# Chunked attention of a six-part decoder: the second batch's set-up units in four groups instead of three

## The chip, the cores and the metric

The kernel runs on the 8 cores of one Trainium2 chip. Each core computes two of the 16 batches, with the same program and no exchange between cores. The metric is the device time of the slowest core in microseconds (us). Engine names are those of the profile: PE is TensorE's matmuls, DVE VectorE, ACT ScalarE, POOL GpSimd, SP the engine that issues most DMAs.

## The reference, cut to what matters

Two decoder layers: self-attention, cross-attention and a feed-forward part, twice, each followed by a layer norm over the residual sum. The change lies in the second layer's self-attention ("chunked" in the kernel):

```python
qkv = jnp.einsum('bse,fe->bsf', x, W_qkv) + b_qkv
qkv = qkv.reshape(b, HEADS, -1, 3 * HEAD_DIM)      # b, 16, 256, 24
q, k, v = jnp.split(qkv, 3, axis=-1)
score = jnp.einsum('bhqd,bhkd->bhqk', q, k) / np.sqrt(HEAD_DIM)
weights = jax.nn.softmax(score, axis=-1)
context = jnp.einsum('bhqk,bhkd->bhqd', weights, v)
context = jnp.transpose(context, (0, 2, 1, 3)).reshape(b, -1, EMB)
out = jnp.einsum('bse,fe->bsf', context, W_out) + b_out
```

Each of the 16 heads has 256 queries and 256 keys of 8 numbers, and the reshape gives a head 16 tokens of the sequence, each cut into 16 pieces; this is why its queries, keys and values are made by many small matmuls.

## The kernel before

`decoder` runs five blocks one after the other: `attention8` as "rope", `wide_attention`, `attention8` as "chunked", `attention8` as "cross", and `experts`. Between blocks all engines meet. In a block every engine has its own program, in one order, and semaphores tie the engines to each other.

`attention8` runs over 2 batches (b) of 4 groups of heads (g), here called bodies b.g, 0.0 to 1.3. A body has 4 steps (`STEPS`). In each step PE makes a `scoresT` (L1041, waits until ACT has done an exponential two steps back) and ACT its exponential (L1142); in every second step PE makes a `weigh` (L1054). Between these stand the body's **units**, which `units` puts in order: the set-up units of the next batch (`made.setups[g]`, only while b is 0), the score chunks of a later group, the turned maxima, the end of the group before (`FG`, `EO`, `EW`, `EN`), and units of the next block ("beside": here cross attention's weights `W`, keys `K` at L479, values `V` at L484). `share` deals a body's units over its four steps. DVE goes through the units in nearly the same order (`delayed` moves the maxima one place forward).

The units that matter here, by their names in the code:

- `X`: PE turns x (L624), ACT copies it (L653).
- `Q0`, `Q1`, `K0`, `K1`: PE makes 32 small f32 matmuls each (64 in the trace's count, L637); DVE writes the whole and its high part (L747, L751); POOL subtracts and lays the rest out (L698 for a query unit, L694 for a key unit) and raises `op_ready`. After both query units SP spreads them with 4 DMAs (L603).
- `V0`, `V1`: the same matmuls (L637), then DVE (L738). `T0`, `T1`: PE turns the values (L643) and ACT copies them (L662).
- `A`: one chunk of scores (L819), reduced by DVE to maxima (L842). A group has 4, and after the fourth DVE writes the negated maxima (L850, L853). The chunks run two groups ahead: body 0.1 holds those of 0.3, body 0.2 those of 1.0.
- `MT`: PE turns the maxima (L828) and DVE adds them to the queries (L862). `FG`: PE turns a group's output (L1065), DVE divides it (L1228, L1231).

The first chunk of 1.0 waits in `scores_wait` (L605) for the spread queries and for all four `op_ready` of the second batch. The first `weigh` of the second batch waits for `T1`. The units that need a PSUM bank take three banks in turn, in program order (`BankPlan`), so that each waits until the third bank user before it has been read.

Of the kernel before, what the change touches and what calls it, by code (L numbers as in the profile page):

```python
# [534 lines left out]
def attention8_operands(k, c, kind, w, context=None):  # L535
# [229 lines left out]
    made = Named()  # L765
# [7 lines left out]
    if cross:  # L773
        keys, v = [[("K", g, i) for i in range(4)] for g in range(NG)], [("V", i) for i in range(4)]
        made.setups = [[("X",), ("Q", 0)] + keys[0], [("Q", 1)] + keys[1], v[:2] + [("Q", 2)] + keys[2], v[2:] + [("Q", 3)] + keys[3]]
        made.last_values = ("V", 3)
    elif rope:
        made.setups = [[("X",), ("Q", 0), ("K", 0)], [("Q", 1), ("K", 1)], [("V",), ("Q", 2), ("K", 2)], [("Q", 3), ("K", 3)]]
        made.last_values = ("V",)
    else:  # L780
        made.setups = [[("X",), ("Q", 0), ("Q", 1), ("K", 0), ("K", 1)], [("V", 0), ("V", 1)], [("T", 0), ("T", 1)], []]
        made.last_values = ("T", 1)
    return made

# [1374 lines left out]
def decoder(nc, ins, out):  # L2159
    with ExitStack() as c:  # L2160
# [5 lines left out]

        wide, cross = of("wide"), of("cross")
        chunked = attention8_operands(k, c, "chunked", of("chunked"))
        chunked_rows = attention8_rows(k, c, "chunked", chunked)
        with ExitStack() as cw:  # L2170
            context = wide_context(k, cw, wide, ins["ctx"])
            operands = wide_operands(k, cw, wide, context, chunked)

            def load_context(act):
                context.load_weights(act)
                context.load(act, 0)

            turned = [("C", i) for i in range(4)]
            made = mixed([("K", p, i, 0) for p in range(4) for i in range(4)], [("V", half, t, 0) for half in range(2) for t in range(CKT)])
            made = [(-1, u) for u in [("W",)] + turned + made]  # L2180
            made[NEXT_CONTEXT_AT:NEXT_CONTEXT_AT] = [(0, u) for u in turned + [("Z",)]]
            with ExitStack() as cr:
                operands8 = attention8_operands(k, cr, "rope", of("rope"))
                attention8(k, "rope", of("rope"), operands8, attention8_rows(k, cr, "rope", operands8), beside=Beside(
                    "wide", made, operands, early=20, last=[(-1, ("X",))] + [(-1, ("Q", p)) for p in range(3)],
                    before_act=load_context, before_pool=operands.set_queries, after_sync=context.load_next))
            wide_attention(k, wide, operands, chunked, chunked_rows)

        context = cross_context(k, c, cross)
        made = [(-1, u) for u in [("W",)] + [("K", g, i) for g in range(2) for i in range(4)] + [("V", i) for i in range(4)]]  # L2190
        late = [("beside", (-1, ("K", g, i))) for g in range(2, NG) for i in range(4)]
        operands = attention8_operands(k, c, "cross", cross, context)
        cross_rows = attention8_rows(k, c, "cross", operands)
        x_turned, q = ("beside", (-1, ("X",))), [("beside", (-1, ("Q", g))) for g in range(NG)]
# [148 lines left out]
```

How the kernel before makes its waits and increments, by code:

```python
    def begin(pe, b, u):  # L225
        if due(no(b, u)):
            pe.wait_ge(freed(b, u), no(b, u))
# [1 line left out]
    def take(eng, b, u):  # L230
        eng.wait_ge(filled(b, u), no(b, u) + 1)
# [1 line left out]
    def after(eng, b, u):  # L234
        eng.wait_ge(freed(b, u), no(b, u) + 1)
# [47 lines left out]
    def pe_unit(pe, b, u):  # L284
        if u[0] == "W":
            return
        begin(pe, b, u)
        if u[0] == "C":
            if u[1] == 0:
                pe.wait_ge(c_ld, (b + 2) * 32)
            for i, t in enumerate(range(4 * u[1], min(4 * u[1] + 4, CKT))):
                last = nc.tensor.transpose(M(b, u)[:, i * 128:i * 128 + CKN[t]], ctx_in[0:CKN[t], t, :],
                                           k.ident[0:CKN[t], 0:CKN[t]])
        elif u[0] == "K":
            a, z = CCUTS[u[2]], CCUTS[u[2] + 1]
            if u[1] == 0:
                after(pe, b, ("C", u[2]))
                if b < 0:
                    pe.wait_ge(wl_ready, 1)
            for wp, cp in PARTS:
                last = nc.tensor.matmul(M(b, u)[:, 0:z - a], wkp[:, wp, u[1] * 128:u[1] * 128 + 128], k.cT[:, u[3], cp, a:z],
                                        start=(wp == cp), stop=(wp == 1), skip_group_check=True)
# [3 lines left out]
                after(pe, b, ("C", t // 4))  # L306
                if b < 0:
                    pe.wait_ge(wl_ready, 2)
            for wp, cp in PARTS:
# [4 lines left out]
    def act_unit(act, b, u):  # L314
        if u[0] == "W":
            act.wait_ge(w_ld, 32)
            for m, parts in ((wk, wkp), (wv, wvp)):
```

## Time and profile before

| | us |
|---|---|
| median of 3 runs | 862.93 (862.35 to 863.67) |
| the profiled execution, its own time | 864.03 |
| its span on the slowest core (core 6) | 862.2 |
| PE busy, share of the span | 736.4, 85% |
| DVE busy | 640.6, 74% |
| ACT busy | 483.3, 56% |
| POOL busy | 412.7, 48% |

The spans of the other cores lie between 852.7 and 859.6 us. The chunked block runs on core 6 from 524.05 us (its first `scoresT`) to about 589 us (cross attention's first maxima), 65 us of 862; bodies 0.0 to 0.3, the only ones that the change touches, take 524 to 561 us. A time in a row counts from the start of that core's span. "Idle before" is the time that an engine stood still ahead of an instruction, and the name behind the arrow is what ended it. The clock column is the granted TensorE clock, 1.00 being 2.4 GHz and 0.50 being 1.2 GHz.

### The profile page before, as it was taken

What the parts mean: (1) busy time and instruction counts of PE and PEld (TensorE: products, weight loads), DVE (VectorE), ACT (ScalarE), POOL (GpSimd) and SP (SyncE); (2) the same over time, 40 slices, a digit from 0 to 9 for tenths busy, and PEclk for the clock granted to TensorE, in tenths of its full rate; (3) what the DMA queues carried; (4) which work ended last, traced back from release to release, by engine and by line L of the source; (5) the groups of instructions that cost most, each with busy time, mean ns of one, the idle gap of its engine ahead of it and who ended that gap; (6) DMA issues with size and microseconds to landing.
All of it is one profiled execution on the core that took longest, in us unless ns stands there. A gap on an engine that the chain in (4) does not pass through costs nothing. (4 is left out here: it accounts for less than half of the span.)

```text
span 862.2 us, 16125 instructions; the slowest of 8 cores (852.7 to 862.2 us)
## 1 busy us (share of the span) xinstructions
PE 736.4 (85%) x5684; PEld 361.9 (42%) x5684; DVE 640.6 (74%) x1359; ACT 483.3 (56%) x910; POOL 412.7 (48%) x358
## 2 busy tenths in 40 slices
PE   1777875888888999999978996886799999999896
PEld 1433431344444555655545664442233333332443
DVE  2667867678888888788887777887887888881445
ACT  1235671345556666566654421663477777676785
POOL 4713350466666666576667682522432226300463
PEclk9979996899999999999999996998899999998899
DMA  6010104000000000000001001100010002000000
GB/s 183 10 41 7 32 1 113 1 20 20 20 20 20 21 20 21 20 20 21 20 2 29 12 15 39 26 2 13 2 33 29 29 29 72 28 2 1 1 1 13
DMA packets 20045, 21.69 MB, mean 25 GB/s; under 512 B 5076, under 2 KB 14038, under 8 KB 19966
## 3 DMA queue, kind: packets, MB, share of 16 engines
q1 hardware_dynamic: 18048, 18.81, 8.2%
q10 hardware_dynamic: 1918, 1.87, 0.8%
q8 instruction: 45, 0.74, 0.4%
q14 instruction: 34, 0.28, 0.1%
HBM read 12.27 MB, written 0.26 MB: 15 GB/s over the span
## 5 line engine op out<-in xcount | busy, mean ns | idle before, releaser
L1661 POOL TENSOR_TENSOR wide_acc<-wide_acc,exps 128x512 f32<-128x512 f32 (+1 forms) x164 | 209.8, 1279 | 88.3 <-ACT exps L1612 75.7
L1142 ACT ACTIVATE exps<-banks 128x512 f32<-128x512 f32 (+1 forms) x272 | 154.1, 597 | 91.0 <-PE banks L1041 89.1
L1612 ACT ACTIVATE exps<-banks 128x512 f32<-128x512 f32 (+1 forms) x208 | 122.2, 597 | 118.0 <-PE banks L1492 107.6
L1700 DVE TENSOR_REDUCE wide_mpart<-banks 128x1 f32<-128x400 f32 (+1 forms) x256 | 138.2, 571 | 47.5 <-PE banks L1470 35.9
L839 DVE TENSOR_REDUCE cross_mpart<-banks 128x1 f32<-128x400 f32 (+1 forms) x256 | 132.6, 568 | 28.3 <-PE banks L815 24.6
L1470 PE MATMUL banks<-keys,wide_Q 128*128 128x400 f16 (+1 forms) x256 | 84.9, 354 | 31.6 <-DVE wide_mpart L1700 23.1
L1504 PE MATMUL banks<-exps,values 128*64 128x256 f32 (+1 forms) x832 | 111.8, 393 | 0.0
L1491 PE MATMUL banks<-wide_Q,keys 128*128 128x256 f16 (+1 forms) x416 | 102.9, 275 | 0.7 <-DVEq L1719 0.7
L1492 PE MATMUL banks<-wide_Q,wide_whole 128*128 128x256 f16 (+1 forms) x416 | 102.6, 275 | 0.0
L329 ACT ACTIVATE keys<-banks 64x512 f16<-64x512 f32 (+1 forms) x128 | 64.0, 500 | 46.6 <-PE banks L301 45.4
L815 PE MATMUL banks<-keys,queries_apart 128*128 128x400 f16 (+1 forms) x256 | 79.7, 348 | 8.2 <-DVE cross_mpart L839 5.9
L1041 PE MATMUL banks<-queries_apart,keys 128*128 128x512 f16 (+1 forms) x208 | 79.8, 392 | 6.0 <-ACT exps L1142 2.3
L353 DVE TENSOR_TENSOR keys<-banks,keys 64x512 f16<-64x512 f32 (+1 forms) x128 | 73.4, 574 | 13.7 <-ACTq L330 9.8
L504 POOL TENSOR_TENSOR keys<-cross_raw,cross_hi 128x512 f16<-128x512 f32 (+1 forms) x32 | 30.2, 946 | 97.2 <-ACT cross_hi L497 97.0
L1054 PE MATMUL banks<-exps,values 128*32 128x256 f32 (+1 forms) x832 | 68.6, 403 | 0.0
L1504 PEld LDWEIGHTS banks<-exps,values 128*64 128x64 f32 (+1 forms) x832 | 51.5, 137 | 36.7 <-issue 18.7
L1470 PEld LDWEIGHTS banks<-keys,wide_Q 128*128 128x128 f16 x256 | 23.5, 98 | 85.7 <-DVE wide_mpart L1700 57.1
L310 PE MATMUL banks<-wide_wv_parts,contextT 128*128 128x512 f16 (+1 forms) x156 | 43.5, 390 | 9.8 <-DVEq L1234 3.3
L1491 PEld LDWEIGHTS banks<-wide_Q,keys 128*128 128x128 f16 (+1 forms) x416 | 41.4, 100 | 19.0 <-ACT exps L1612 3.5
L815 PEld LDWEIGHTS banks<-keys,queries_apart 128*128 128x128 f16 x256 | 22.8, 99 | 60.9 <-DVE cross_mpart L839 46.3
L1492 PEld LDWEIGHTS banks<-wide_Q,wide_whole 128*128 128x128 f16 (+1 forms) x416 | 41.5, 100 | 16.1 <-issue 0.5
L333 ACT ACTIVATE values<-banks 128x512 f32<-128x512 f32 (+1 forms) x52 | 30.9, 595 | 27.7 <-PE banks L310 27.4
(243 smaller groups left out, 1132.3 us busy)
## 6 DMA issues: line engine op xcount, KB each, us to landing
wide_whole<-keys SPq DMA_DIRECT2D x32, 200.1 KB, 3.1
moe_whole<-in_moe_w SPq DMA_DIRECT2D x16, 256.0 KB, 3.1
wide_whole<-in_ctx ACTq DMA_DIRECT2D x1, 768.0 KB
wide_whole<-in_ctx SPq DMA_DIRECT2D x1, 768.0 KB
wide_whole<-in_wide_wk ACTq DMA_DIRECT2D x1, 512.0 KB, 6.2
wide_whole<-in_wide_wv ACTq DMA_DIRECT2D x1, 512.0 KB, 7.6
queries_apart<-room SPq DMA_DIRECT2D x32, 16.0 KB, 1.8
room<-in_wide_wq SPq DMA_DIRECT2D x1, 512.0 KB, 3.3
```

Source lines behind the costliest of these rows:

```text
L353: nc.vector.tensor_tensor(K1[o, u[1] % 4, i, a:z], M(b, u)[r, 0:z - a], K1[r, u[1] % 4, i, a:z], ALU.subtract)
L815: last = nc.tensor.matmul(out[:, 0:z - a], QZ[:, par, 4 * g + j, t * 128:t * 128 + 128], KO[:, par, g, a:z], start=True, stop=True, skip_g ...
L839: nc.vector.tensor_reduce(mpart[:, t, j, part:part + 1], k.ps[:, score_banks[ch % AB], 0:cuts[part + 1] - cuts[part]], AX.X, ALU.max).then ...
L1041: nc.tensor.matmul(psB[0:kn[kt], i], KO[:, par, g, kt * 128:kt * 128 + kn[kt]], QZ[:, par, 4 * g + 2 * i:4 * g + 2 * i + 2, :], start=True ...
L1142: nc.scalar.activation(P[0:kn[kt], (g * STEPS + s) % 8].rearrange("p j q -> p (j q)"), psB[0:kn[kt], s % 2], ACT.Exp, scale=SCALE).then_in ...
L1470: nc.tensor.matmul(k.ps[:, SCORE_BANKS[ch % AB], 0:z - a], Q1[:, p % 4, i, t * 128:t * 128 + 128], K1[:, p % 4, i, a:z], start=True, stop= ...
L1491: nc.tensor.matmul(out, K1[:, p % 4, i, ks], Q1[:, p % 4, i, :], start=True, stop=False, skip_group_check=True)
L1492: last = nc.tensor.matmul(out, K2[:, p % 2, i, ks], Q2[:, p % 4, i, :], start=False, stop=True, skip_group_check=True)
L1504: last = nc.tensor.matmul(psO[i * DQ:(i + 1) * DQ, 0:S], V[0:kn[t], t, (2 * p + i) * DQ:(2 * p + i + 1) * DQ], P[0:kn[t], (p * KT + t) % 8 ...
L1612: nc.scalar.activation(P[0:kn[t], (p * KT + t) % 8].rearrange("k i q -> k (i q)"), psB[0:kn[t], (p * KT + t) % 2], ACT.Exp, scale=SCALE).t ...
L1661: nc.gpsimd.tensor_tensor(out[0:kn[t]], out[0:kn[t]], exps_of(p, t)[0:kn[t]], ALU.add).then_inc(p_summed, 1)
L1700: nc.vector.tensor_reduce(mpart[:, t, 1 - i, part:part + 1], k.ps[:, SCORE_BANKS[ch % AB], 0:cuts[part + 1] - cuts[part]], AX.X, ALU.max). ...
```

## The change

```diff
     else:
-        made.setups = [[("X",), ("Q", 0), ("Q", 1), ("K", 0), ("K", 1)], [("V", 0), ("V", 1)], [("T", 0), ("T", 1)], []]
+        made.setups = [[("X",), ("Q", 0), ("Q", 1)], [("K", 0), ("K", 1)], [("V", 0), ("V", 1)], [("T", 0), ("T", 1)]]
         made.last_values = ("T", 1)
```

The four lists are the set-up units of bodies 0.0 to 0.3. The first batch's set-up, which lies in `wide_attention`, takes the lists end to end and so keeps its order. Every engine has the same instructions as before. In bodies 0.0 to 0.3 PE's order becomes (| parts the steps, c stands for a unit of cross attention, A20 is the first of four chunks two groups ahead):

```
body  before                                         after
0.0   A10 A11 A12 | A13 MT0 cW A20 | X A21 Q0 Q1     A10 A11 A12 | A13 A20 MT0 | cW A21 X
      | A22 K0 A23 K1                                | A22 Q0 A23 Q1
0.1   cK A20 | MT1 A21 | V0 A22 | FG1 A23 V1         cK A20 | MT1 A21 | K0 A22 | FG1 A23 K1
0.2   cK A20 | MT2 A21 T0 | cK A22 | FG2 A23 T1      cK A20 | MT2 A21 V0 | cK A22 | FG2 A23 V1
0.3   cK A20 | A21 MT3 | cK A22 | A23 FG3            cK A20 | MT3 A21 T0 | cK A22 | FG3 A23 T1
```

DVE, from the end of body 0.0 to the first chunk of 1.0 (the L842 that follows the last row of each piece). Before, the key units (`chunked_bk`) come first and the value units (`chunked_bv`) last:

```order
L747 TENSOR_TENSOR room<-banks,chunked_bk 128x512
L751 SCALAR_TENSOR_TENSOR room<-banks,chunked_lo,chunked_bk_low 128x512
L747 TENSOR_TENSOR room<-banks,chunked_bk 128x512
L751 SCALAR_TENSOR_TENSOR room<-banks,chunked_lo,chunked_bk_low 128x512
L842 TENSOR_REDUCE chunked_mfull<-banks 128x2 x2
L862 TENSOR_TENSOR queries_apart<-banks,queries_apart 32x256 x4
L842 TENSOR_REDUCE chunked_mfull<-banks 128x2
L738 TENSOR_TENSOR room<-banks,chunked_bv 128x8x64
L842 TENSOR_REDUCE chunked_mfull<-banks 128x2
```

DVE after the change, the same stretch:

```order
L842 TENSOR_REDUCE chunked_mfull<-banks 128x2 x2
L862 TENSOR_TENSOR queries_apart<-banks,queries_apart 32x256 x4
L842 TENSOR_REDUCE chunked_mfull<-banks 128x2
L747 TENSOR_TENSOR room<-banks,chunked_bk 128x512
L751 SCALAR_TENSOR_TENSOR room<-banks,chunked_lo,chunked_bk_low 128x512
L842 TENSOR_REDUCE chunked_mfull<-banks 128x2
L850 SCALAR_TENSOR_TENSOR minus_max<-chunked_mfull,zero 128x8
L853 SCALAR_TENSOR_TENSOR minus_max<-chunked_mfull,minus_max 128x8
L1228 RECIPROCAL chunked_rsum<-banks 128x8
L1231 TENSOR_TENSOR chunked_O<-banks,chunked_rsum 128x32 x2
L747 TENSOR_TENSOR room<-banks,chunked_bk 128x512
L751 SCALAR_TENSOR_TENSOR room<-banks,chunked_lo,chunked_bk_low 128x512
```

`K1` is now DVE's last piece of work ahead of the first chunk of 1.0, where `V1` was before.

PE from the end of body 0.1 into body 0.2; the L637 is `V1` before, and the second L819 is the first chunk of 1.0:

```order
L1065 MATMUL banks<-identity,chunked_oT 128x128 x2
L819 MATMUL banks<-room,queries_apart 128x256 x2
L637 MATMUL banks<-room 32x64 x32
L1041 MATMUL banks<-queries_apart,room 128x512
L479 MATMUL banks<-contextT,cross_wk_parts 128x512 x3
L819 MATMUL banks<-room,queries_apart 128x256 x2
L1041 MATMUL banks<-queries_apart,room 128x512
L1054 MATMUL banks<-exps,room 32x256 x4
L828 MATMUL banks<-identity,minus_max 128x128 x2
L819 MATMUL banks<-room,queries_apart 128x256 x2
L643 MATMUL banks<-identity,room 128x128 x4
L1041 MATMUL banks<-queries_apart,room 128x512
```

PE after the change, the same stretch; the first L637 is now `K1`, the second `V0`:

```order
L1065 MATMUL banks<-identity,chunked_oT 128x128 x2
L819 MATMUL banks<-room,queries_apart 128x256 x2
L637 MATMUL banks<-room 32x64 x32
L1041 MATMUL banks<-queries_apart,room 128x512
L479 MATMUL banks<-contextT,cross_wk_parts 128x512 x3
L819 MATMUL banks<-room,queries_apart 128x256 x2
L1041 MATMUL banks<-queries_apart,room 128x512
L1054 MATMUL banks<-exps,room 32x256 x4
L828 MATMUL banks<-identity,minus_max 128x128 x2
L819 MATMUL banks<-room,queries_apart 128x256 x2
L637 MATMUL banks<-room 32x64 x32
L1041 MATMUL banks<-queries_apart,room 128x512
```

`K1` stands one `scoresT` and one cross key unit ahead of the chunk that needs it, and `V0` stands where `T0` (L643) was. On POOL the first of cross attention's key units (L504) moves from behind the two L694 to ahead of them. SP's order is the same.

## Rows read from the trace of the kernel before

**Rows 1.** Spans and granted clock of the cores: the slowest.
```profile
core 6: 862.2 us, clock 0.951
```

**Rows 2.** The page, part 1: busy time, share of the span, instructions.
```profile
PE 736.4 (85%) x5684; PEld 361.9 (42%) x5684; DVE 640.6 (74%) x1359; ACT 483.3 (56%) x910; POOL 412.7 (48%) x358
```

**Rows 3.** Windows of core 6: busy by engine, clock, DMA share, GB/s.
```profile
540.00:545.00 5.00, 2.25 (x30) 0.95 (x32) 3.34 (x8) 2.72 (x6) 4.44 (x3) 0.99 0.08 16
...
550.00:555.00 5.00, 4.93 (x51) 2.28 (x40) 4.25 (x14) 4.43 (x9) 1.16 (x1) 1.00 0.11 34
```

**Rows 4.** Timeline of PE, core 6: start, length, instruction, idle before and releaser.
```profile
524.05 0.59 PE L1041 MATMUL banks<-queries_apart,room 128*128 128x512 f16 x1 [2.22 <-PEq L1433]
...
544.78 1.86 PE L637 MATMUL banks<-room 128*32 128x64 f32 x64 [1.82 <-DVE room L751]
...
549.06 1.10 PE L637 MATMUL banks<-room 128*32 128x64 f32 x64
550.10 0.39 PE L1041 MATMUL banks<-queries_apart,room 128*128 128x512 f16 x1
...
550.97 0.38 PE L819 MATMUL banks<-room,queries_apart 128*128 128x256 f16 x2
...
560.98 0.39 PE L1041 MATMUL banks<-queries_apart,room 128*128 128x512 f16 x1 [0.58 <-DVEq L864]
```

**Rows 5.** Timeline of DVE, core 6.
```profile
529.66 0.69 DVE L842 TENSOR_REDUCE chunked_mfull<-banks 128x2 f32<-128x512 f32 x1 [0.98 <-PE banks L819]
...
533.35 0.69 DVE L842 TENSOR_REDUCE chunked_mfull<-banks 128x2 f32<-128x512 f32 x1
535.95 0.69 DVE L842 TENSOR_REDUCE chunked_mfull<-banks 128x2 f32<-128x512 f32 x1 [1.90 <-PE banks L819]
...
543.38 0.69 DVE L747 TENSOR_TENSOR room<-banks,chunked_bk 128x512 f32<-128x512 f32 x1 [1.27 <-POOLq L700]
543.99 0.74 DVE L751 SCALAR_TENSOR_TENSOR room<-banks,chunked_lo,chunked_bk_low 128x512 f16<-128x512 f32 x1
544.93 1.29 DVE L842 TENSOR_REDUCE chunked_mfull<-banks 128x2 f32<-128x512 f32 x2 [0.20 <-issue]
546.14 1.18 DVE L862 TENSOR_TENSOR queries_apart<-banks,queries_apart 32x256 f16<-32x256 f16 x4
547.44 0.69 DVE L842 TENSOR_REDUCE chunked_mfull<-banks 128x2 f32<-128x512 f32 x1
...
549.33 0.69 DVE L842 TENSOR_REDUCE chunked_mfull<-banks 128x2 f32<-128x512 f32 x1
...
550.50 0.20 DVE L1228 RECIPROCAL chunked_rsum<-banks 128x8 f32<-128x8 f32 x1
...
551.18 1.03 DVE L738 TENSOR_TENSOR room<-banks,chunked_bv 128x512 f32<-128x512 f32 x1
552.41 1.29 DVE L842 TENSOR_REDUCE chunked_mfull<-banks 128x2 f32<-128x512 f32 x2 [0.20 <-issue]
...
589.23 1.05 DVE L839 TENSOR_REDUCE cross_mpart<-banks 128x1 f32<-128x400 f32 x2
```

**Rows 6.** Timelines of SP and POOL, core 6: queries spread, last key unit.
```profile
543.25 2.81 SPq L603 DMA_DIRECT2D queries_apart<-room  x4
...
545.97 2.41 POOL L694 TENSOR_TENSOR room<-room 128x512 f16<-128x512 f32 x1 [0.18 <-issue]
```

**Rows 7.** Windows of one microsecond, core 6, columns as in rows 3.
```profile
545.00:546.00 1.00, 1.00 (x51) 1.00 (x45) 1.00 (x2) 0.00 (x0) 0.82 (x2) 0.50 0.34 66
...
589.00:590.00 1.00, 0.15 (x1) 0.10 (x1) 0.92 (x5) 0.00 (x0) 0.60 (x1) 0.65 0.14 33
...
596.00:597.00 1.00, 1.00 (x6) 0.57 (x5) 0.71 (x2) 0.41 (x1) 0.97 (x1) 0.94 0.00 0
```

**Rows 8.** Timeline of core 0: first scoresT, cross attention's first maxima.
```profile
525.71 0.59 PE L1041 MATMUL banks<-queries_apart,room 128*128 128x512 f16 x1 [2.55 <-PEq L1433]
...
589.71 2.97 DVE L839 TENSOR_REDUCE cross_mpart<-banks 128x1 f32<-128x400 f32 x6
```

## The prediction

> **What bounds the kernel now.** I first read the spans of the cores [rows 1]: core 6 ends last, at 862.2 us, and its profile is the one on the page. The profiled execution took 864.03 us, 1.8 us more than that span and 1.1 us more than the median of 862.93. All sums below are differences on core 6 in that execution; I add them to the median. Part 1 of the page [rows 2] shows PE busy for 85% and DVE for 74% of the span: neither is the bound everywhere, so the stretch that the change touches has to be read for itself. That stretch is bodies 0.0 to 0.3 of the chunked block, from 524.05 us to the first `scoresT` of body 1.0 at 560.98 [rows 4].
>
> It falls into two halves. In the windows [rows 3], PE is busy for 2.25 of 5 us at 540 to 545, in bodies 0.0 and 0.1, and for 4.93 of 5 at 550 to 555, in body 0.2, with DVE at 4.25. So the first half is held up by waits, and the second is full on PE and nearly full on DVE. The timelines name the waits of the first half. DVE waits 1.90 us at 535.95, because the chunk that it wants stands behind `Q0` and `Q1` on PE, and 1.27 us at 543.38, where `K1` wants a buffer that POOL has to release [rows 5]; PE waits 1.82 us at 544.78 until `K1` has left its bank [rows 4]. The change moves work from the half that waits into the half that is full. The question is what the first half gains by it, and whether the second has room.
>
> **Part 1: what bodies 0.0 and 0.1 gain.** After the change DVE should never wait there, so its work can be added up. Prices, from start to next start [rows 5]: two chunks' maxima 1.21 (544.93 to 546.14), one 0.60; a fourth chunk with the negated maxima 1.17 (549.33 to 550.50); `MT` 1.30 (546.14 to 547.44); a query or key unit 1.55 (543.38 to 544.93), 1.35 to the end of its second instruction; `FG` 0.68 (550.50 to 551.18); a value unit 1.23 (551.18 to 552.41).
>
> The start: before, the chunk's maxima at 529.66 come after an idle 0.98, then `MT0` and the cut of cross attention's weights, and the next maxima at 533.35, 3.69 us later. Now A20 stands ahead of `MT0` on both engines. Its maxima fill the idle 0.98, and A21 takes the place of the row at 529.66. On PE it stands one `scoresT` further back, which at the low clock is 0.43 us, so it comes at 530.09 and A22 at 533.78. From there: A22 0.60, A23 with the negated maxima 1.17, `Q0` and `Q1` 3.10, A20 and A21 1.21, `MT1` 1.30, A22 0.60, `K0` 1.55, A23 1.17, `FG1` 0.68, `K1` 1.35 with 0.1 for its drain: 12.8 us, so `K1` is written at 546.6.
>
> Then comes the wait that the change creates. The next PE chunk, the first of group 1.0, needs all key units through POOL. POOL takes 2.41 us for one [rows 6]. Before, the last one began at 545.97 and ended at 548.4, while PE still had `V1` and other units to do, and the chunk went at 550.97 without a wait. Now it can begin at 546.75 and ends at 549.2, so the chunk goes at 549.4. Queued behind it on PE is all of body 0.2, and DVE and ACT wait for PE. PE's last work ahead of it is one `scoresT` and the cross key unit, which waits for `K0`'s bank (read by 543.2) and ends at about 544.1. So PE stands still for some 5.3 us, where `V0` and `V1` would have filled 2.1 of them. Still, 549.4 is **1.6 us earlier** than 550.97. Bounds: if DVE's chain meets a wait that I missed, the gain can go down to 0; if the 1.35 us and drains overlap better, it is 2.2. I take 1.6.
>
> The query side does not decide: `Q1` is written at 538.7, POOL ends it at about 542.3, and SP then issues 4 DMAs, 2.81 us before [rows 6], to 545.1. For their landing 4 us are left; before, from 546.06 to the chunk at 550.97, it had 4.9 without a wait.
>
> **Part 2: what bodies 0.2 and 0.3 have to take.** From the chunk at 550.97 to the `scoresT` at 560.98 PE took 10.0 us, of which 0.58 were a wait for `MT3` [rows 4]. `MT3` now stands a chunk earlier, so this wait should go: **-0.6**. `T0` and `T1` only move from body 0.2 to 0.3, inside the stretch: 0. `V0` and `V1` come in: 1.04 us each (549.06 to 550.10) [rows 4], **+2.1**. DVE takes 2 x 1.23 more, but its floor stays below PE's: 549.9 + 8.5 + 2.5 - 0.6 = 560.3 against 549.4 + 9.4 + 2.1 = 560.9.
>
> New waits inside: `V1` takes the bank that `V0` used, and `T0` follows `V1` by only seven PE entries, while DVE writes `V1` last in body 0.2; `FG3` takes `MT3`'s bank. Neither wait is in the trace before. From below it is 0, from above 1.5 (`T0` has to await a whole value unit and its drain). By the order of DVE's work I expect PE to stand 0.7: **+0.7**.
>
> **Part 3: the clock.** In the stretch before, the granted clock is 1.2 GHz at 545 to 546 [rows 7]: it fell after PE had been busy for 2.25 of 5 us [rows 3], and `V0` took 1.86 us where `V1` at 2.4 GHz took 1.10 [rows 4]. What that costs, core 0 shows, where the fall did not come: from its first `scoresT` to cross attention's first maxima it takes 64.0 us [rows 8], core 6 65.2 [rows 4, 5]. So one such stretch costs 1.2 us. After a longer wait the low clock lasts longer: it falls at 589 to 590 after PE had stood still, and is back at 596 to 597 [rows 7], over 7 us of matmuls that could cost half of that, 3.6. Now the fall at 545 should go (its cost is in the 550.97, so Part 1 has it), and one should come in the new 5.3 us gap, with body 0.2 behind it, which is full on PE. Bounds 0 and 3.6; I take 1.5, near the row that has a measured price, a little above since the gap is longer: **+1.5**.
>
> The Trainium skill (TensorE: Matmul & The Clock Gate, What's actually happening) advises, for a model of a kernel's time, not to fit the number of slow matmuls, since the ramp is below 1% of a typical span. Here the whole effect in dispute is 0.3% of the span, and the row of the clock above bears on it; by the page's rule the clock term would be left out and the sum would be 0.6.
>
> **The sum.** -1.6 - 0.6 + 2.1 + 0.7 + 1.5 = **+2.1 us**. Batch 1's bodies are the same instructions in the same order on PE and DVE, both nearly full, so a later start of body 1.0 should be carried to the block's end and, since engines meet there, to the end of the program. Forecast: 862.93 + 2.1 = **865.0 us**. What a measurement can tell from no change is 0.2%, 1.7 us, so this is just over.
>
> **Rivals.**
> - **The clock costs nothing or little.** PE's clock falls only as `V0` and `V1` begin, or the matmuls at the low clock hide under DVE, which has 7 to 8 us of its own work in body 0.2. Then the sum is +0.6: 863.5, within 0.2%. Core 0, where no fall came at the same gap before, speaks for it; the gap, now three times as long, speaks against it. Chance 0.22. The rule of the Trainium skill named above would lead here.
> - **The clock stays low for as long as at 590.** Sum 0.6 + 3.6 = 4.2: 867.1. PE was busy for 0.15 us in the window of that fall [rows 7], and in the new gap it is busy for none. It decides if PE is the bound through bodies 0.2 and 0.3. Chance 0.16.
> - **Faster: the second half has room.** The lead of 1.6 is kept and the wait on `MT3` goes, and `V0` and `V1` fit into PE time that is free because DVE and not PE is the bound there. Its point: DVE's 2.5 us more must hide too, which needs idle time on DVE, and the row at 550 to 555 shows 0.75 of 5 us. Then -1.6 - 0.6 + 0.4 = -1.8: 861.1. Chance 0.08.
> - **The lag is taken up later.** Batch 1's end has waits on both engines; if it ends by something that does not shift, the time stays at about 863. I see no transfer that it waits for. Chance 0.12.
> - The change doing nothing is excluded: the order of all four engines differs.
>
> **How the numbers follow.** Forecast 0.42, long low clock 0.16: slower 0.58. Clock hidden 0.22 and taken up later 0.12: within 0.2% 0.34. Faster 0.08. The range from 862.0 to 867.6 leaves out most of the faster case and the tail of the long low clock, under 0.2 together; the terms' own bounds (gain 0 to 2.2, waits 0 to 1.5) lie within it.
>
> **What would show it.** In the changed kernel's timeline of PE, the first chunk of group 1.0 should follow an idle time of about 5 us, ended by POOL's key unit, at 25.3 us after the block's first `scoresT` (26.9 before). `K1` on DVE should have no wait ahead of it. The clock should read 0.50 for some microseconds behind the gap, with value units of 1.8 us, and 1.00 before it. The first `scoresT` of body 1.0 should come 39.0 us after the first, 36.9 before. Wrong it would be if the gap is under 3 us, if `V0` runs at 1.10 us, or if the block's length (65.2) does not grow with body 1.0's start.

## The result and the profile after

The changed kernel takes 867.4 us (median), against 862.93 before. The ratio is 1.0048, with a 95% interval of 1.0036 to 1.0061, so the change costs 3.1 to 5.3 us, about 4.1. The forecast was 2.1. Every time given here is the median of all executions of a kernel, while ratios and intervals leave out those executions in which the cores of a die ran visibly slower at a lower clock. The profiled execution took 866.48 us (864.03 before), and its slowest core is now core 2. From the spans of the cores and part 1 of the page, changed kernel, to be read against [rows 1, 2]:

```profile
core 2: 864.7 us, clock 0.947
...
PE 735.8 (85%) x5684; PEld 359.0 (42%) x5684; DVE 641.8 (74%) x1359; ACT 483.3 (56%) x910; POOL 412.2 (48%) x358
```

The instructions are as many as before, and no engine is busier by more than 1.2 us. So the time went into waits and, as the windows below show, into the clock.

Timeline of PE, changed kernel, core 2, from the block's first `scoresT` to that of body 1.0; it answers to [rows 4]:

```profile
522.84 0.58 PE L1041 MATMUL banks<-queries_apart,room 128*128 128x512 f16 x1 [2.42 <-PEq L1433]
...
539.94 1.10 PE L637 MATMUL banks<-room 128*32 128x64 f32 x64
540.97 0.39 PE L1041 MATMUL banks<-queries_apart,room 128*128 128x512 f16 x1
542.00 0.82 PE L479 MATMUL banks<-contextT,cross_wk_parts 128*128 128x512 f16 x3 [0.63 <-DVE room L751]
549.08 0.59 PE L819 MATMUL banks<-room,queries_apart 128*128 128x256 f16 x2 [6.26 <-issue]
...
551.78 1.94 PE L637 MATMUL banks<-room 128*32 128x64 f32 x64
...
556.98 1.10 PE L637 MATMUL banks<-room 128*32 128x64 f32 x64 [0.47 <-DVE room L738]
...
560.12 0.63 PE L643 MATMUL banks<-identity,room 128*128 128x128 f32 x4 [0.19 <-DVEq L742]
...
563.60 0.38 PE L1041 MATMUL banks<-queries_apart,room 128*128 128x512 f16 x1
```

To be seen: the `K1` unit runs at 539.94 on PE, and the first chunk of group 1.0 follows at 549.08 after 6.26 us in which PE stood still. The profile puts that wait down to nothing ("issue"); what ends just ahead of it is POOL's key unit, below. Then `V0` takes 1.94 us, `V1` and `T0` wait 0.47 and 0.19, and body 1.0 starts at 563.60. From the first `scoresT` the chunk comes at +26.24 us (+26.92 before), body 1.0 at +40.76 (+36.93 before, so 3.8 later now).

DVE, changed kernel, core 2; it answers to [rows 5]:

```profile
533.88 0.19 DVE L850 SCALAR_TENSOR_TENSOR minus_max<-chunked_mfull,zero 128x8 f16<-128x8 f32 x1
...
542.08 0.69 DVE L842 TENSOR_REDUCE chunked_mfull<-banks 128x2 f32<-128x512 f32 x1
542.87 1.32 DVE L850 SCALAR_TENSOR_TENSOR minus_max<-chunked_mfull,zero 128x8 f16<-128x8 f32 x1
544.28 0.19 DVE L853 SCALAR_TENSOR_TENSOR minus_max<-chunked_mfull,minus_max 128x8 f16<-128x8 f32 x1
544.37 0.20 DVE L1228 RECIPROCAL chunked_rsum<-banks 128x8 f32<-128x8 f32 x1
...
545.12 0.69 DVE L747 TENSOR_TENSOR room<-banks,chunked_bk 128x512 f32<-128x512 f32 x1 [0.19 <-issue]
545.73 0.74 DVE L751 SCALAR_TENSOR_TENSOR room<-banks,chunked_lo,chunked_bk_low 128x512 f16<-128x512 f32 x1
549.77 0.69 DVE L842 TENSOR_REDUCE chunked_mfull<-banks 128x2 f32<-128x512 f32 x1 [3.30 <-PE banks L819]
551.89 0.69 DVE L842 TENSOR_REDUCE chunked_mfull<-banks 128x2 f32<-128x512 f32 x1 [1.43 <-PE banks L819]
...
555.18 0.69 DVE L842 TENSOR_REDUCE chunked_mfull<-banks 128x2 f32<-128x512 f32 x1 [1.50 <-PE banks L819]
```

POOL, changed kernel, core 2; it answers to [rows 6]:

```profile
541.15 1.15 POOL L504 TENSOR_TENSOR keys<-cross_raw,cross_hi 128x512 f16<-128x512 f32 x1 [0.28 <-issue]
542.26 2.35 POOL L694 TENSOR_TENSOR room<-room 128x512 f16<-128x512 f32 x1
546.60 2.33 POOL L694 TENSOR_TENSOR room<-room 128x512 f16<-128x512 f32 x1 [1.98 <-DVEq L754]
```

Read the two together. DVE's wait of 1.27 us ahead of `K1` is gone, `K1` is written at 546.47, POOL works on it from 546.60 to 548.93, and PE's chunk starts 0.15 us later. But the tiny instruction that negates the maxima (L850, 8 numbers a partition) takes 1.32 us at 542.87, where it took 0.19 at 533.88, and POOL's instruction of 2.35 us lies beside it. DVE has nothing to do from 546.47 on and waits 3.30 us through the gap; behind the gap, in body 0.2, it waits for PE twice more, 1.43 + 1.50 = 2.93 us, so PE is the bound there. Windows of one microsecond, changed kernel, core 2, columns as in [rows 3]:

```profile
543.00:544.00 1.00, 0.00 (x0) 0.00 (x0) 1.00 (x1) 1.00 (x2) 1.00 (x1) 0.96 0.49 95
544.00:545.00 1.00, 0.00 (x0) 0.00 (x0) 0.77 (x5) 0.21 (x1) 0.61 (x1) 0.50 0.54 102
...
553.00:554.00 1.00, 1.00 (x29) 0.61 (x22) 0.65 (x3) 0.00 (x0) 0.00 (x0) 0.50 0.00 0
554.00:555.00 1.00, 1.00 (x7) 0.54 (x5) 0.00 (x0) 0.64 (x2) 0.00 (x0) 0.92 0.00 0
```

The clock falls to 1.2 GHz inside the gap and is back only at about 554, after 5 us of matmuls. Before, on core 6, it was low from 545 to about 548.2, a little over 3 us: through `V0` and the three groups of matmuls behind it. Two more windows before, core 6, of the kind in [rows 7]:

```profile
547.00:548.00 1.00, 1.00 (x10) 0.20 (x8) 0.87 (x3) 0.35 (x1) 1.00 (x1) 0.50 0.10 18
548.00:549.00 1.00, 1.00 (x12) 0.36 (x4) 0.97 (x2) 0.25 (x1) 0.82 (x2) 0.83 0.00 0
```

All eight cores of the changed kernel show the same as core 2: gap 5.48 to 6.26 us, `V0` 1.94 us, body 1.0 at +40.3 to +41.2, the block 68.5 to 69.6 us long. Before, six cores had 65.1 to 65.3, and cores 0 and 4, without the fall at 545, 64.0 and 63.8. In three cores of the changed kernel (1, 5, 7) the clock also falls once earlier, behind a wait of 1.5 us ahead of `MT1`, and `K0` takes 1.79 to 1.94 us there.

### The profile page after: what moved, and what is told of

It is laid out like the page before. It is cut to its first block and busy times, and to the rows that moved or that the text cites. A ratio compares the mean times of both kernels' runs of the same rounds, so it can differ in the third digit from the quotient of the medians.

```text
span 864.7 us, 16125 instructions; the slowest of 8 cores (859.5 to 864.7 us)
## 1 busy us (share of the span) xinstructions
PE 735.8 (85%) x5684; PEld 359.0 (42%) x5684; DVE 641.8 (74%) x1359; ACT 483.3 (56%) x910; POOL 412.2 (48%) x358
## 5 line engine op out<-in xcount | busy, mean ns | idle before, releaser
L839 DVE TENSOR_REDUCE cross_mpart<-banks 128x1 f32<-128x400 f32 (+1 forms) x256 | 132.7, 569 | 28.1 <-PE banks L815 24.4
L504 POOL TENSOR_TENSOR keys<-cross_raw,cross_hi 128x512 f16<-128x512 f32 (+1 forms) x32 | 30.1, 944 | 100.6 <-ACT cross_hi L497 100.1
L1054 PE MATMUL banks<-exps,values 128*32 128x256 f32 (+1 forms) x832 | 68.5, 402 | 0.0
L1504 PEld LDWEIGHTS banks<-exps,values 128*64 128x64 f32 (+1 forms) x832 | 51.4, 137 | 36.7 <-issue 18.7
L815 PEld LDWEIGHTS banks<-keys,queries_apart 128*128 128x128 f16 x256 | 22.9, 99 | 60.5 <-DVE cross_mpart L839 46.0
```

The costliest lines, as they stand in the source:

```text
L815: last = nc.tensor.matmul(out[:, 0:z - a], QZ[:, par, 4 * g + j, t * 128:t * 128 + 128], KO[:, par, g, a:z], start=True, stop=True, skip_g ...
L839: nc.vector.tensor_reduce(mpart[:, t, j, part:part + 1], k.ps[:, score_banks[ch % AB], 0:cuts[part + 1] - cuts[part]], AX.X, ALU.max).then ...
L1504: last = nc.tensor.matmul(psO[i * DQ:(i + 1) * DQ, 0:S], V[0:kn[t], t, (2 * p + i) * DQ:(2 * p + i + 1) * DQ], P[0:kn[t], (p * KT + t) % 8 ...
```

## The experiments

My theory after the result: the loss is the gap, which puts `V0` and `V1` behind it instead of into it, with the clock that falls in it. Rivals: keys behind the body's first chunks are bad as such; the split of work as such; the clock is a symptom. All ratios are to the kernel before, timed on the same chip, with 95% intervals; one thousandth is 0.86 us. Positions are counted from the block's first `scoresT`, over all eight cores. Every kernel computes the whole result.

### e1: values back beside the keys

```diff
-made.setups = [[X, Q0, Q1], [K0, K1], [V0, V1], [T0, T1]]
+made.setups = [[X, Q0, Q1], [K0, K1, V0, V1], [T0, T1], []]
```

> Half of the change: key units in body 0.1, but the value units stay in 0.1 behind them and the turns in 0.2 as before. Theory (the gap): the cost of the change is the wait of the first chunk of group 1.0 for the last key unit through POOL, about 7 us in which PE has nothing because no value units stand there, and the low clock that follows. Here V0 and V1 (2.1 us on PE, 2.5 on DVE) lie in that gap, so it should be under 1.5 us, no fall of the clock, and the time 862.0 to 863.5, not above before. Rival (late keys cost as such, since DVE and POOL get them later whatever stands behind): slower by 1.5 us or more, 864.5 to 866.

Measured: 861.31 us, ratio 0.9981 (0.9964 to 0.9997). The chunk comes at +24.0 to +24.9, after a gap of 1.3 to 2.2 us. In seven cores (gap up to 1.84 us) the clock stays at 1.00 behind it; in core 6 (gap 2.17 us) it falls, and that core's block is the longest. Body 1.0 comes at +34.4 to +36.3, the block is 62.8 to 64.5. PE, core 1, PE, core 6, and DVE's second half of `K1`, core 1:

```profile
546.04 0.39 PE L1041 MATMUL banks<-queries_apart,room 128*128 128x512 f16 x1
546.27 0.81 PE L479 MATMUL banks<-contextT,cross_wk_parts 128*128 128x512 f16 x3
548.92 0.38 PE L819 MATMUL banks<-room,queries_apart 128*128 128x256 f16 x2 [1.83 <-issue]
...
547.98 0.61 PE L819 MATMUL banks<-room,queries_apart 128*128 128x256 f16 x2 [2.17 <-DMA queries_apart<-room]
...
544.22 0.74 DVE L751 SCALAR_TENSOR_TENSOR room<-banks,chunked_lo,chunked_bk_low 128x512 f16<-128x512 f32 x1
```

The key units lie in body 0.1 as in the changed kernel, and the kernel is the fastest of all, so their place in that body is not the harm. But `K1` is not as late as in the changed kernel: with four units to deal out, it stands further forward, and DVE's second instruction for it starts at +19.9 (above), against +22.9 in the changed kernel (545.73, core 2) and +19.9 before [rows 5]. So e1 does not test a late `K1`; e10 below does. In two cores (2 and 6) the releaser is the DMA that spreads the queries: in this order the query side, which the prediction rightly left aside for the changed kernel, comes last there.

### e2: values late, keys where they were

```diff
+made.setups = [[X, Q0, Q1, K0, K1], [], [V0, V1], [T0, T1]]
```

> The other half: keys in body 0.0 as before, body 0.1 without set-up units, values in 0.2 and turns in 0.3 as in the changed kernel. Theory (the gap): POOL is done with the keys long before the first chunk of group 1.0, which should come 1.5 to 2.5 us earlier than before; V0 and V1 give 2.1 us back in body 0.2; time 862.4 to 863.9. Rival (crowding: the second half is full on PE and DVE, and V0 and V1 there cost their 2.1 us and new bank waits whatever happened ahead of it): 864.5 to 866.5.

Measured: 862.34 us, 1.0004 (0.9991 to 1.0018). There is no gap at the chunk. It comes at +24.2 to +26.3, on average 1.0 us earlier than before, where I had expected 1.5 to 2.5. But the emptied body 0.1 has a wait of its own: in every core PE stands 3.1 us ahead of a chunk there, and the clock falls in this wait or just behind it. PE, core 1:

```profile
544.91 0.61 PE L819 MATMUL banks<-room,queries_apart 128*128 128x256 f16 x2 [3.12 <-DVE chunked_mfull L842]
```

From the chunk to body 1.0 it takes 12.3 to 13.1 us, where it was 10.0 [rows 4]; the 12.3 is core 5, where the clock was back at 1.00 by the chunk, and in the others part of the rest is the low clock. So `V0` and `V1` behind the chunk cost 2 us or more there. Body 1.0 comes at +36.7 to +39.4 and the block is 64.9 to 67.6 long, on average 1.6 us longer than before, while the time shows no loss; the interval of about 1.2 us either way leaves room for some of that, and the rest stays open. The changed kernel reaches body 1.0 another 2.5 us later on average: 0.7 of it at the chunk, the rest behind it.

### e3, e10, e11: other splits

```diff
+e3_keys_split:  [[X, Q0, Q1, K0], [K1, V0], [V1, T0], [T1]]
+e10_split_kept: [[X, Q0, Q1, K0], [K1, V0, V1], [T0, T1], []]
+e11_late_v1:    [[X, Q0, Q1], [K0, K1, V0], [V1, T0], [T1]]
```

> Four groups cut otherwise: X Q0 Q1 K0 | K1 V0 | V1 T0 | T1. Same instructions. K1 is first of body 0.1's set-up, V0 stands between it and the first chunk of group 1.0, and Q0, Q1, K0 have a score chunk between each two, so that DVE's wait of 1.9 us behind Q0 and Q1 should go. Theory: no gap over 1 us at the chunk, chunk 1.5 us earlier than before, one value unit more in body 0.2: time 861 to 863. Rival (four groups are worse however cut, since the second half is full): 864 or more.

> X Q0 Q1 K0 | K1 V0 V1 | T0 T1 | none: the first two groups as in e3, with both value units in body 0.1 and the turns in 0.2 as in the kernel before. Theory: in e3 the early part gains and V1 in body 0.2 gives it back (from the chunk to body 1.0 it takes 11 to 12.3 us there, 10.0 before); here the chunk comes at about 24.6 us and body 1.0 at 34.6 to 35.2, 860.5 to 862. Rival: the units dropped from 0.2 make body 0.1 longer by as much, 862.5 or more.

> X Q0 Q1 | K0 K1 V0 | V1 T0 | T1: e1 with V1 moved on into body 0.2 and T1 into 0.3. Between e1 (V units 2 and 3 ahead of the chunk) and the changed kernel (none). Theory: one value unit stands in the gap; the gap at the chunk is about 2 us longer than e1's 1.3 to 1.8, short enough for the clock to hold in part of the cores, and 1.0 us of V1 is added behind: 862.5 to 864.5, between e1 and the changed kernel. Rival (cost only with the clock's fall): like e1, 861 to 862.

Measured, e3: 864.03 us, 1.0017 (0.9997 to 1.0037), gap 1.8 in all cores, `V1` 1.58 to 1.94 in half of them, block 64.3 to 65.7. Gap and time are above what I expected, and the time is at the rival's bound; a miss.

e10: 862.81 us, 1.0000 (0.9983 to 1.0017), no gap at the chunk, block 64.5. The chunk comes at +25.6 to +25.8 and body 1.0 at +36.2 to +36.3, later than expected, and there is no gain; a miss. Its fall lies elsewhere: in every core PE waits 2.4 us ahead of `MT1` in body 0.1, and `K1` takes 1.93 or 1.94 us. PE and DVE, core 3:

```profile
539.30 0.27 PE L828 MATMUL banks<-identity,minus_max 128*128 128x128 f16 x2 [2.39 <-DVE room L751]
...
540.80 1.94 PE L637 MATMUL banks<-room 128*32 128x64 f32 x64
```

DVE's second instruction for `K1` starts at +22.1 in all cores of e10, 2 us or more later than before, and the kernel is no slower to within 1.5 us. So late keys as such are not the harm, as long as the values stand beside them.

e11: 863.39 us, 1.0014 (0.9999 to 1.0029), as expected between e1 and the changed kernel; gap 2.2 to 3.1, the clock fell in all cores (`V1` 1.48 to 1.94), block 65.1 to 65.6. It is the cleanest pair with e1: `K1`'s second instruction starts at about +19.8 on DVE and the chunk comes at +24.4 on average in both; with `V1` moved behind the chunk and `T1` into body 0.3, body 1.0 comes at +36.8 instead of +34.9. One value unit of 1.04 us out of the gap costs 1.9 us there.

Together: with both `V0` and `V1` on PE ahead of the chunk, the clock falls behind it in no core (e10) or in one (e1); with one of them there is a gap of 1.8 to 3.1 us and a fall in half of the cores or in all; with none, in the changed kernel, a gap of 5.5 to 6.3 and a fall in all.

### e4: the gap filled with matmuls

Here 22 matmuls of 512 columns, whose result the chunk overwrites, stand ahead of the waiting chunk. They change nothing but what PE does in the gap. The diff is cut: `out` is the chunk's own bank.

```diff
+        if kind == "chunked" and G == 4 and ch == 0:
+            pe.wait_ge(s_free, n + 1 - back[ch])
+            for _ in range(22):
+                nc.tensor.matmul(out, QZ[:, 0, 0, 0:128], QZ[:, 0, 0:2, :], start=True, stop=True, ...)
         if ch == 0:
             made.scores_wait(pe, setup_at + 1, g)
```

> The changed kernel with 22 matmuls of 512 columns added on PE ahead of the first chunk of group 1.0; they write the chunk's own bank, which the chunk overwrites, and wait for nothing that the chunk does not, except that they don't wait for POOL. About 4.8 us of work in a gap of 6.3 to 7. Theory: of the 3.8 us that body 1.0 starts late, 2.3 are the low clock behind the gap. The chunk should come at the same time after the block's first scoresT (26.2 us), the clock stay at 1.00, V0 take 1.10 us and not 1.9, and the time be 864.5 to 865.7. Rival (DVE hides the slow matmuls): 867 to 868, as the changed kernel.

Measured: 864.77 us, 1.0020 (1.0006 to 1.0034). PE, core 3 (lines below the insert are 4 higher):

```profile
544.17 4.91 PE L811 MATMUL banks<-queries_apart 128*128 128x512 f16 x22
550.61 0.38 PE L823 MATMUL banks<-room,queries_apart 128*128 128x256 f16 x2 [1.53 <-issue]
...
552.14 1.10 PE L637 MATMUL banks<-room 128*32 128x64 f32 x64
```

The chunk comes no earlier and no later (+25.7 or +26.3), `V0` is back at 1.10 us, and body 1.0 comes at +38.0 to +38.6 instead of +40.3 to +41.2. The block is 66.2 to 67.1 long, some 2.3 us less than the changed kernel's, and the time is less by 0.0028 x 863 = 2.4 us, give or take 1.6 by the two intervals. So the clock is no symptom but a cause: by the positions it is 2.3 of the 3.8 us by which body 1.0 is late, and useless matmuls buy that back.

### e5, e8, e12: what stretches the negated maxima

L850 reads two inputs from SBUF. First I gave it a form with one (e5), and at last took POOL's work away from beside it (e12).

```diff
-            nc.vector.scalar_tensor_tensor(out=cols[:, :, :, M_ROW], in0=mfull[:], scalar=-1.0,
-                                           in1=k.zero[:]..., op0=ALU.mult, op1=ALU.add)
+            nc.vector.tensor_scalar(cols[:, :, :, M_ROW], mfull[:], -1.0, None, ALU.mult)
```

> The changed kernel, with DVE's first write of the negated maxima (L850, 1.3 us in body 0.1 beside POOL's key unit, 0.2 us elsewhere) as a multiplication with one input from SBUF in place of two. Theory (two SBUF inputs have to wait for POOL's instruction beside them): L850 in body 0.1 takes 0.4 us or less, K1 and the first chunk of group 1.0 come 0.6 to 1.1 us earlier (25.2 to 25.6 us after the block's first scoresT), time 866.0 to 867.0. Rival (something else held DVE there, such as the spread of the queries landing): L850 stays at 1.3 and the chunk at 26.2.

Measured: 872.24 us, 1.0111 (1.0098 to 1.0124), the chunk at +26.1 to +27.0, a miss. DVE and POOL, core 6:

```profile
548.11 1.75 DVE L850 TENSOR_SCALAR minus_max<-chunked_mfull 128x8 f16<-128x8 f32 x1
...
547.45 2.36 POOL L694 TENSOR_TENSOR room<-room 128x512 f16<-128x512 f32 x1
```

With one input it waits longer, until POOL's instruction ends (549.8). The block is as long as in the changed kernel in seven cores (68.5 to 69.0), 70.9 in one; the rest of the loss had to lie ahead of it. The same edit in the kernel before (e8) shows that alone:

> The kernel before with the one-input form of L850 alone. It prices that edit apart from the order. In the trace of before L850 is stretched by 0.2 to 0.7 us in a few of its 24 places only. Theory: 0 to 1 us less, 862 to 863.2, hardly to be told from before. If it gives 2 us or more, the form helps in places that have nothing to do with the change.

Measured: 867.38 us, 1.0054 (1.0042 to 1.0066), block 64.5 to 65.1, a miss as well. It is 4.9 us less than e5, so the change costs about the same on top of this edit as without it. The loss lies ahead of the chunked block: its first `scoresT` comes at 526.5 us on average over the cores, against 522.8 before. Some 2.5 us of that are one place in the rope block, alike in all cores; DVE and POOL, core 1:

```profile
113.33 2.72 DVE L850 TENSOR_SCALAR minus_max<-rope_mfull 128x8 f16<-128x8 f32 x1
...
113.24 2.77 POOL L418 MEMSET wide_whole<- 128x3202 f16 x1 [0.15 <-issue]
```

The one-input form is held up through a whole memset of POOL. What makes up the rest of the 3.7 us stays open. In the kernel before the two-input form lies beside the same memset (POOL's at 109.93, core 1) and takes 0.20:

```profile
110.02 0.20 DVE L850 SCALAR_TENSOR_TENSOR minus_max<-rope_mfull,zero 128x8 f16<-128x8 f32 x1
```

Then (e12) `K0`'s last step (L694) went from POOL to DVE, where it stands ahead of L850, so that POOL is idle beside L850:

```diff
-        if u[0] not in "QK":
+        if u[0] not in "QK" or chunked and b == 0 and u == ("K", 0):
             return
...
+                if b == 0 and u == ("K", 0):
+                    dve.wait_ge(op_ready, n)
+                    nc.vector.tensor_tensor(KO..., xs[:, 0]..., hi[:, 0]..., ALU.subtract)
```

> After the change, with the last step of the first key unit (K0's subtract of 128x512, line 694) on DVE instead of POOL, so that POOL does nothing while DVE negates the maxima of body 0.1 (line 850). The step takes 2.30 us on DVE, as K1's did. Theory (L850 takes 1.3 us instead of 0.19 because POOL works beside it): L850 is back at 0.19 to 0.20 in all cores, and the chunk comes 2.4 - 1.1 = 1.3 us later than the +25.7 to +26.8 of after: +27.0 to +28.0. Time, with the rest carried on: about 868 to 869.5. Rival (L850 is long there for a reason of its own, for instance what stands ahead of it on DVE): it keeps 1.3 us, and the chunk comes 2.4 us later, at +28.1 or more, time 870.

Measured: 868.41 us, 1.0065 (1.0048 to 1.0082). The negation takes 0.19 or 0.20 in all eight cores, and the chunk comes at +27.1 to +28.2, about as expected. DVE, core 2 (lines moved by up to 7):

```profile
539.74 2.38 DVE L758 TENSOR_TENSOR room<-room 128x512 f16<-128x512 f32 x1
542.24 0.69 DVE L848 TENSOR_REDUCE chunked_mfull<-banks 128x2 f32<-128x512 f32 x1
543.03 0.20 DVE L856 SCALAR_TENSOR_TENSOR minus_max<-chunked_mfull,zero 128x8 f16<-128x8 f32 x1
```

The time is inside the expected range too. That settles it: POOL's work beside it is what makes 1.32 us of 0.19.

### e6, e9, e7: the last key unit, on DVE and twice

The way from `K1` on PE through DVE and POOL to the chunk should set the gap's end. Its last step was put on DVE (e6; as in the diff above, for `K1`), then done twice on POOL (e9, which also adds a drain of POOL behind each key step):

```diff
+                for _ in range(2 if b == 0 and u[1] == 1 else 1):
                     nc.gpsimd.tensor_tensor(KO..., x_, h_, ALU.subtract)
+                    pool.drain()
```

> The changed kernel, with the last step of the second batch's K1 (L694 on POOL, 2.3 to 2.4 us) done by DVE right behind L751. Takes POOL out of the way to the first chunk of group 1.0. Theory (the gap): DVE needs some 0.8 to 1.2 us for it in place of 2.3 and two hand-overs, so the chunk comes 1.3 to 1.8 us earlier, at 24.5 to 25.0 us, and the time falls by about as much: 865 to 866.3. Rival (PE and DVE are the bound behind the chunk and the lead is lost there): 867 or more.

> The changed kernel with POOL's step for the second batch's K1 (L694, 2.3 us) done twice. Doubles the suspected wait. Theory (K1 through POOL sets the first chunk of group 1.0 and nothing behind it has slack): chunk 2.4 to 2.6 us later, at 28.2 to 29.3 us after the block's first scoresT, block 71.0 to 71.8, time up by the same: 869.5 to 870.3. The clock is low in the gap already, so no more than a half microsecond on top. Rival (slack behind the chunk takes part of it): under 869.

Measured: on DVE 865.49 us, 1.0035 (1.0023 to 1.0047). That is inside the time that I expected, but its interval overlaps the changed kernel's (1.0036 to 1.0061), and the chunk still comes at +25.6 to +26.2: in its mechanism a miss, since DVE takes as long for it as POOL. DVE, core 3:

```profile
546.62 2.30 DVE L757 TENSOR_TENSOR room<-room 128x512 f16<-128x512 f32 x1
```

Done twice: 870.37 us, 1.0098 (1.008 to 1.0117), about 4 us more than the changed kernel, the chunk 2.5 us later (+28.2 or +28.8) after a gap of 8.0 to 8.8 us, the block 71.5 to 72.4 long. So the gap's end follows this step one for one, and the time follows with some more.

The last kernel (e7) put e1's order, `K1`'s step on DVE and the one-input negation together:

> The order of e1 (keys in body 0.1, values behind them, turns in 0.2) with both edits: K1's last step on DVE and one SBUF input at L850. In e1 1.3 to 2.2 us of wait are left ahead of the first chunk. Theory: they go, no fall of the clock; chunk at 23 to 24 us; 0.5 to 1.5 us under e1: 859.8 to 861. Rival: DVE is the bound in e1 and its extra microsecond takes the lead away: 861 to 862.

Measured: 866.55 us, 1.0045 (1.003 to 1.006), only 0.8 us under e8, the kernel before with the same negation. The chunk comes at +24.5 to +25.0, not at 23 to 24; PE's wait did not go but moved one unit forward, 1.4 to 2.3 us ahead of the cross key unit, and the clock held behind it. This is no version to keep, a miss.

## Why the prediction was right on the direction and half the size

- **The gap** was forecast at 5.3 us; it is 5.5 to 6.3, and the clock fell in it, as forecast. That POOL's key unit ends it held: the changed kernel's PE goes 0.15 us after POOL, and a POOL step done twice moves the chunk by 2.5 us. (The profile names no releaser there, where I had expected POOL's name.)
- **The first half's gain, -1.6, was mis-sized.** It is 26.24 - 26.92 = -0.7 on core 2. The step that failed is the price of "a fourth chunk with the negated maxima 1.17 (549.33 to 550.50)" for body 0.1. That row comes from a moment when POOL was idle. In the new order `K0`'s POOL step lies beside it, and the same stretch takes 2.29 us (542.08 to 544.37), 1.1 more. The rest of the chain of steps was right to 0.2 us.
- **The wait for `MT3`, -0.6**, went, as forecast. **`V0` and `V1`, +2.1**: 2.1 at the full clock. **New waits, +0.7**: 0.47 + 0.19 = 0.66.
- **The clock, +1.5, was mis-sized too.** From the chunk to body 1.0 core 2 took 14.52 us, before 10.01. Less the three terms above that leaves 14.52 - 10.01 + 0.58 - 2.08 - 0.66 = 2.35; with the gap filled, the block is shorter by some 2.3 and the kernel by 2.4. I had stayed near 1.2 us, taken from core 0 (64.0 us) against core 6 (65.2) before. That row does not price a fall. Core 0 is 1.06 us ahead when body 0.1 begins (+13.87 against +14.93), before the fall at 545, because its clock was back at 1.00 some 2.3 us sooner in body 0.0; at body 1.0 it is 1.20 ahead (+35.73 against +36.93). So the fall itself cost 0.1 us there: core 0, without it, lost most of its lead again in waits for DVE, such as 0.67 us at 552.99. In the changed kernel 5 us of matmuls run at the low clock, against some 3 before, and PE is the bound, as DVE waits 2.93 us for it behind the gap; there the low clock costs 2.35. That 1.5 came as near as it did is luck, since the row priced something else. PE before, core 6, then core 0:

```profile
538.98 0.39 PE L1041 MATMUL banks<-queries_apart,room 128*128 128x512 f16 x1
...
539.58 0.39 PE L1041 MATMUL banks<-queries_apart,room 128*128 128x512 f16 x1
...
552.99 0.63 PE L643 MATMUL banks<-identity,room 128*128 128x128 f32 x4 [0.67 <-DVEq L742]
...
561.44 0.39 PE L1041 MATMUL banks<-queries_apart,room 128*128 128x512 f16 x1 [0.58 <-DVEq L864]
```

- **The sum.** -0.7 - 0.6 + 2.1 + 0.7 + 2.35 = +3.85 on core 2, and the block's length grew by 3.8 (65.2 to 69.0). The time grew by 3.1 to 5.3, so that it is carried to the end held, and the rival by which the lag is taken up later fell.
- **The rivals.** The long low clock (+4.2) hits the measured total best, but for a clock of 2.35 and a lost gain of 0.9, not for 3.6. That the clock costs nothing fell in all eight cores. That the second half has room fell with DVE's waits.

In three cores (1, 5, 7) one sign did not come as forecast: the clock was not at 1.00 all the way to the gap, as `K0` ran at the low clock there. It cost nothing at the chunk, which came earliest in these three (+25.7).

On the contention, the row is 1.32 against 0.19 us. The Trainium skill (GPSIMD Engine Reference, Specifications) says that GpSimd shares its SBUF interfaces with VectorE, with contention for DVE instructions in a two-port mode or with two SBUF inputs; this agrees with the two-input form beside POOL's `tensor_tensor`, and had I weighed it, the row at 549.33 would not have served. The 0.20 us of the two-input form beside a memset of POOL does not fit that sentence, and there the measurement decides. The one-input form was held up for 2.72 us through a memset. The Trainium skill (VectorE: DVE Perf Modes, Mode 2×_2P) has a mode in which a single-source instruction in SBUF takes both read ports, which fits; that this mode was taken here no run shows.

On the clock, the advice not to fit the ramp since it is below 1% of a typical span (the Trainium skill, TensorE: Matmul & The Clock Gate, What's actually happening), which the prediction set aside, holds for the size: 2.3 us are 0.3% of the span. It would still have left out 2.3 of 3.8 us of the effect here.

## What to carry to other kernels

Work that fills a wait is worth more than its own time: moving 2.1 us of units out of a gap cost that, and 2.3 us of low clock behind it, so look first at what stands on the engine between a producer's last step and its consumer. Take the price of a small DVE instruction from a row that has the same company on POOL as the new place will have, and the price of a low clock from a place where PE is the bound: before, where waits for DVE took back what a core without the fall had gained, it cost 0.1 us at body 1.0; behind the new gap it cost 2.35. And test a moved group apart from its neighbours: with the keys in body 0.1 and the values left beside them (e1), the kernel is 0.2% faster than before (861.31 us, 0.9981), though its interval, up to 0.9997, barely leaves out no change.

## What the runs showed that I had not expected

- **The price of a gap does not follow from its length.** With the gap filled it is 12.3 us from chunk to body 1.0. Behind a gap of 5.5 to 6.3 us it is 14.3 to 15.0 in the changed kernel; behind 8.0 to 8.8 (e9) 15.0 to 15.1; but behind 6.9 to 7.7 (e12) 13.6 to 14.0, with `V0` at 1.23 to 1.70 instead of 1.94. Nor does a fall follow from a gap's length alone. In e1 gaps of 1.3 to 1.8 us brought none, and one of 2.17 did; in e3 a gap of 1.8 us brought one in four of eight cores, and in the kernel before a wait of 1.8 us in six of eight; gaps of 2.2 to 3.1 brought one in every core in e11. What sets it beyond that stays open.
- **When the negation is let go.** The two-input form ends some 0.4 us before POOL's instruction (changed kernel 544.19 and 544.61; e1, core 1, 1.77 us long), the one-input form with it (e8: 116.05 and 116.01). A memset of 2.77 us holds up the second (2.72 us in all eight cores) and not the first (0.20).
- **The engine is not what makes `K1`'s step slow.** 128x512, float16 written to every 16th place, takes 2.30 us on DVE and 2.33 on POOL, while L504, of the same size and types, takes 1.15 on POOL. I put the difference down to the way it writes; no run changed that alone.
